# Reordering the hand-over from attention to the expert layer in a gated cross-attention and mixture-of-experts kernel

### Which function is being tuned?

```python
x = x + tanh(g_xattn[0]) * xattn(layernorm(x), ctx, ctx, mask, wq, bq, wk, bk, wv, bv, wo, bo)
# expert layer, on t = rows of layernorm(x)
logits = t @ Wr + br
gates  = max(softmax(logits)); idx = argmax(softmax(logits))
xn = layernorm(t) * ln_g + ln_b
h  = relu(xn @ W1[idx] + b1[idx])
y  = (h @ W2[idx] + b2[idx]) * gates
x  = x + tanh(g_ffn[0]) * y
```

### Which lines change?

It reorders instructions on four engines. On VectorE `first_table` moves into round 14 of the loop, `first_values` ahead of the last comparisons of `rank(0)`, routing of the last tiles behind the residual of tile z, and `logits(z)`, the ranks of tiles 11 to 14 and `gate(z)` ahead of the first weight copies. On TensorE `first_ids` moves from behind eight to behind four attention chunks, `ranks(1)` and `counts(1)` from behind the first `hidden` half to ahead of `first_bias`, two groups of three matmuls whose results nobody reads are added around `transpose_O(z)`, and the group ahead of slot 0 grows from five to eight. ScalarE and GpSimd get another order of the same operations.

```diff
-WARM = (6, 3, 4, 5)
+WARM = (6, 3, 4, 8)
@@ GpSimd
             gather(1)
+            rstd2(z)
             gather(2)
-            rstd2(z)
@@ ScalarE
             W1_copy(0, 0, 1)
+            gate_exp(y - 1)
             W1_copy(0, 1, 1)
-            gate_exp(y - 1)
             z_row(y)
+            W2_high(0, 0)
             gate_exp(y)
-            W2_high(0, 0)
+            x2_row(z)
+            W2_high(0, 1)
             e.wait_ge(g["dve_lnb"], 1)
             layer_in(0)
-            x2_row(z)
-            W2_high(0, 1)
+            z_row(z)
             layer_in(1)
-            z_row(z)
             gate_exp(z)
@@ VectorE, round 14 of the loop
                 if n == NT - 2:
-                    for _ in range(3):
-                        next(early)
+                    together(table, itertools.islice(early, 3))
@@ VectorE, behind the loop
+            first_values()
             e.wait_ge(g["pool_iota"], 1)
             e.wait_ge(g["pe_PT"], 3 * z)
-            together(itertools.islice(early, 5), itertools.islice(table, 5))
+            for _ in range(5):
+                next(early)
             resid(y)
-            together(early, table)
-            first_values()
+            for _ in early:
+                pass
             stats2(y)
...
             norm(z)
-            together(router(y - 1))
-            logits(y)
-            together(router(y))
...
+            together(router(y - 1))
             resid(z)
             stats2(z)
             gate(y - 1)
+            logits(y)
+            together(router(y))
             gate(y)
...
+            logits(z)
+            together(router(z), rank(1))
+            gate(z)
             e.wait_ge(g["dve_slot"], 1)
             regs(0)
...
-            logits(z)
-            together(router(z), rank(1))
             W2_low(0, 0)
             W2_low(0, 1)
-            gate(z)
             regs(1)
             W1_copies(1)
@@ TensorE
-            attend(z, range(8))
+            attend(z, range(4))
             first_ids()
-            attend(z, range(8, NC))
+            attend(z, range(4, NC))
             counts(0)
+            warm(WARM[1], pS[:, 3, :])
             transpose_O(z)
+            warm(WARM[1], pS[:, 3, :])
             project(z)
+            ranks(1)
+            counts(1)
+            warm(WARM[3], pS[:, 3, :])
             first_bias()
-            warm(WARM[3], pS[:, 3, :])
             transpose_z(0)
             hidden(0, 0)
             transpose_z(1)
-            ranks(1)
-            counts(1)
             hidden(0, 1)
```

### Where does the old version spend its time?

The page is one execution under the profiler, slowest core; times in us unless marked ns, Lnnn a source line. Parts: engine busy times, 40 slices in busy tenths (PEclk is TensorE's granted clock), DMA queues, the critical chain, the costliest instruction groups (busy, mean ns, idle before and its releaser), DMA issues.

```text
span 303.0 us, 7807 instructions
## 1 busy us (share of the span) xinstructions
PE 279.0 (92%) x2512; PEld 249.1 (82%) x2512; DVE 197.4 (65%) x670; ACT 166.2 (55%) x444; POOL 141.0 (47%) x266
## 2 busy tenths in 40 slices
PE   7899999999999999999876999999999999999960
PEld 3568897888888888887476998999888899889950
DVE  3579589999999999888748845664355433344530
ACT  3333566777777777665553744876438344534530
POOL 2435247778777765433834152485213433314230
PEclk9799999999999999999677999999999999999995
DMA  6999995110004555451330031311111111120320
GB/s 149 286 293 374 376 380 179 49 38 35 37 36 161 177 187 174 177 162 51 94 120 37 1 108 56 105 61 56 55 55 38 52 57 57 56 54 22 90 64 12
DMA packets 19855, 34.63 MB, mean 114 GB/s; under 512 B 2518, under 2 KB 14612, under 8 KB 19801
## 3 DMA queue, kind: packets, MB, share of 16 engines
q1 hardware_dynamic: 15513, 21.28, 21.5%
q0 software_dynamic: 4144, 12.62, 13.3%
q10 hardware_dynamic: 144, 0.07, 0.1%
HBM read 27.60 MB, written 6.75 MB: 113 GB/s over the span
## 4 chain that ended last, share of the span: by engine, by line
PE 78%; DVE 9%; issue 4%; DMA 2%; POOL 2%; ACT 1%; SPq 1%; DVEq 1%; POOLq 0%; ACTq 0%
PE pS L1815 21%; PE pB L1889 15%; PE pB L1591 10%; PE pB L1611 6%; PE pT L1501 6%; PE pA L1501 5%; PE pS L1545 3%; PE pA L1524 2%; PE pT L1524 2%; DMA cst<-in_consts_dram 2%; DVE mx L908 2%; PE pT L1621 2%; DVE Pb L916 1%; PE pS L1496 1%; PE pT L1860 1%
## 5 line engine op out<-in xcount | busy, mean ns | idle before, releaser
L1815 PE MATMUL pS<-znf,W1c 128*128 128x128 f32 x576 | 74.3, 284 | 4.7 <-DVE ticks L1268 3.0
L1815 PEld LDWEIGHTS pS<-znf,W1c 128*128 128x128 f32 x576 | 70.1, 199 | 8.1 <-issue 5.9
L1889 PE MATMUL pB<-W2p,hT 128*128 128x256 f32 x408 | 53.4, 285 | 0.4 <-POOL W2p L443 0.4
L1889 PEld LDWEIGHTS pB<-W2p,hT 128*128 128x128 f32 x408 | 49.6, 189 | 2.0 <-issue 1.2
L1280 DVE TENSOR_SCALAR hA<-pS,b1s 128x128 f32<-128x128 f32 x72 | 20.3, 344 | 46.1 <-PE pS L1815 43.4
L437 POOL DMA_INDIRECT out_dram<-yo,idxs x17 | 17.8, 1047 | 68.8 <-DVE yo L1308 58.0
L751 ACT ACTIVATE hA<-pS,b1s 128x128 f32<-128x128 f32 x72 | 20.6, 368 | 42.9 <-PE pS L1815 39.2
L1591 PEld LDWEIGHTS pB<-VB,PT 128*128 128x128 f32 (+1 forms) x320 | 38.1, 192 | 3.8 <-issue 3.8
L1591 PE MATMUL pB<-VB,PT 128*128 128x51 f32 (+1 forms) x320 | 39.7, 272 | 1.1 <-DVE xs L938 0.5
L613 ACT ACTIVATE Pb<-Pb 128x616 f32<-128x616 f32 x32 | 23.0, 717 | 19.8 <-DVE Pb L916 19.6
L420 POOL DMA_INDIRECT zin<-rows_dram,idxg x21 | 21.3, 1015 | 15.9 <-issue 11.2
(11 more groups left out here) (271 smaller groups left out, 501.5 us busy)
## 6 DMA issues: line engine op xcount, KB each, us to landing
W1s<-in_L_ffn_W_dram SPq DMA_DIRECT2D x8, 1024.0 KB, 10.2
W2s<-in_L_ffn_W_dram SPq DMA_DIRECT2D x8, 1024.0 KB, 11.3
rows_dram<-pay POOLq DMA_DIRECT2D x16, 260.0 KB, 3.0
xs<-in_x_dram SPq DMA_DIRECT2D x3, 512.0 KB, 7.6
W2s<-in_sel_dram SPq DMA_DIRECT2D x1, 385.0 KB
zin<-rows_dram,idxg POOLq DMA_INDIRECT x21, 3.4
out_dram<-yo,idxs POOLq DMA_INDIRECT x17
W1s<-in_L_xattn_wk_dram SPq DMA_DIRECT2D x1, 256.0 KB, 3.0
```

The source lines that it names most:

```text
L1815: t = e.matmul(pS[:, 2 * (s % 2) + n, 128 * c:128 * c + 128], W1c[k][n][:, 128 * c:128 * c + 128], znf[s % 2][:, 128 * k:128 * k + 128], s ...
L1889: t = e.matmul(o, hT[s % 2][a][:, 128 * c:128 * c + 128], W2p[b_][c // 2][:, D * (c % 2):D * (c % 2) + D], start=False, stop=(c == 7 and a ...
```

### How fast was the old version?

| what | before |
|---|---|
| median of three runs | 306.06 us (304.93 to 306.83) |
| profiled execution, its time | 304.93 us |
| profiled execution, its span | 303.0 us |
| TensorE busy | 279.0 us (92%) |
| VectorE busy | 197.4 us (65%) |
| ScalarE busy | 166.2 us (55%) |
| GpSimd busy | 141.0 us (47%) |
| chain that ended last | PE 78%, DVE 9%, issue 4% |
| granted clock, 144 to 145 us and 146 to 155 us | 1.00 and 0.50 |
| granted clock, 156 to 162 us, 163 to 165 us, 166 to 167 us | 1.00, 0.50, 1.00 |
| second `hidden` half of slot 0, clock 1.00 | 2.03 us |

### What happened to the run time?

The kernel now needs 1.4% more time.

| | before | after |
|---|---|---|
| median | 306.43 us (304.93 to 306.83, 4 runs) | 310.87 us (309.49 to 312.66, 4 runs) |
| ratio to before, with its 95% interval | | 1.0142 (1.0094 to 1.0192) |
| profiled execution, its time | 304.93 us | 310.29 us |
| profiled execution, its span | 303.0 us | 308.4 us |
| TensorE busy | 279.0 us | 281.2 us |

The change makes the kernel 1.4% slower. The forecast was 307.0 us, with a range up to 310.2 us, so the time lies above it.

What follows compares the result with a forecast made beforehand. TensorE was taken to bound the kernel, with the last chain passing through VectorE between 130 and 170 us. The terms summed to -0.7 to +4 us depending on the clock, likeliest +1.0, giving 307.0 us, range 303.8 to 310.2.

Steps and rivals of the forecast that it cites:

- The wait for the routing: TensorE behind the projection of tile z: `ranks(1)` needs the routing of tile y, so TensorE idles about 2.6 us.
- Seven more table steps in round 14: VectorE in the loop's round 14: +1.5 us up to the attention of tile z, about 0.4 us of it back.
- Tile z reaches its projection 1.1 us late: Projection of tile z: starts about 1.1 us later; at full clock it takes 1.1 instead of 2.13 us, making this even.
- The first hidden half ends 0.8 us late: Slot 0's first hidden half on TensorE: ends about 0.8 us later with the clock held, 2 to 4 us without.
- the case without: Full clock not held on TensorE up to slot 0: the first hidden half ends 2 to 4 us later.
- The wait for VectorE's tick: TensorE's 3.0 us wait ahead of slot 1's first hidden half: hardly shrinks, -0.3 us.
- The second slow stretch: TensorE's later half-clock stretch, 163 to 165 us before the change: worth 1.2 us, may or may not vanish.
- The sum: Whole kernel: -0.7 to +0.5 us with luck in the clock, +2 to +4 us without, likeliest +1.0 us.
- luck in the clock: Whole kernel, if TensorE gets the full clock: the sum is -0.7 to +0.5 us.
- The case without the clock: Whole kernel, without luck in TensorE's clock: the sum is +2 to +4 us.

### Why was the prediction too low?

The main cause of the slowdown, 1.0142 of before (1.0094 to 1.0192), is a new wait on TensorE. The calls that rank tiles 11 to 14 moved directly behind the projection of tile z, and VectorE now routes tile y, which these calls need, only behind that projection's residual, statistics and gate. TensorE stands still for 2.64 us, and the eight dummy matmuls behind the wait run at the half clock, 3.46 us. With the routing alone put back, the kernel took 306.28 us, 0.9978 of before. With only this pair of moves applied to the kernel before, it took 1.0112 of before (1.0050 to 1.0173), and with the ranks moved but the routing left early 0.9943.

In the profiled executions the changed kernel is 0.8 us late before the change acts; this is taken off below where it says so.

- *The wait for the routing, forecast at 2.6 us.* Right: 2.64 us in the trace, and 2.6 us in every kernel that kept both moves.
- *Seven more table steps in round 14 cost 1.5 us, and 0.4 us comes back.* The mechanism was right and both sizes were too large: round 14 grew by 0.95 us, since the steps fill the gaps between three dependent ones that stood there already, and 0.28 us came back up to tile z's normalised output. Putting the table back moved nothing that can be told apart (1.0137 beside 1.0142).
- *Tile z reaches its projection 1.1 us late, and the full clock makes this even, if the added dummies hold it.* They didn't hold it in the profiled execution: the clock fell at 146.7 us all the same and came back at 150.1 us, inside the projection, which took 1.47 us, beside 2.13 us before. The projection ended 1.2 us late, the 0.8 us taken off.
- *The first hidden half ends 0.8 us late with the clock held, 2 to 4 us without.* It ended 3.8 us late (4.6 us less 0.8): the case without. The half itself ran at full clock in 2.05 us, as forecast. The upper end of 4 was too low by the forecast's own terms: with the dummies and the half both at the half clock they add up to 1.1 + 2.6 + 1.25 = 5.0 us.
- *The wait for VectorE's tick shrinks by 0.3 us.* The tick is VectorE's sign that slot 1's weights are in place. This step failed, in its sign too. From the end of the first half to the start of slot 1 the kernel took 6.05 us instead of 5.59, 0.46 us more. The forecast had seen that the gate of tile z now waits for ScalarE and stands before the weight subtractions, but not what this pushes onto the path. Reading slot 0's expert number now stands between the gate and the subtractions, and 1.23 us pass there, where before it fell into a wait. The subtractions took 2.37 us instead of 1.28, because the gate now comes first and so GpSimd's two subtractions run beside them. With VectorE's old order put back in that place alone the stretch fell to 3.71 us and the kernel to 308.08 us, 1.0077 of before.
- *The second slow stretch may or may not vanish.* It stayed: the two halves behind the tick took 5.50 us before and after. They took 3.9 us in every kernel whose wait ahead of them was 1.5 to 1.7 us, and 5.5 to 6.1 us where it was 3.0 to 4.4 us.
- *The sum.* The likeliest case was put at +1.0 us, between -0.7 to +0.5 us with luck in the clock and +2 to +4 us without. This is the step that failed most. The clock was treated as luck, though the forecast itself had a wait of 2.6 us right ahead of the dummies. In the two profiled executions with a projection at full clock ahead of them, the eight dummies took 3.45 us behind the wait and 1.89 us without it; each of these is one execution. The case without the clock, at +4, and the tick at +0.46 instead of -0.3 would have given about 311 us, where 310.87 was measured.

The overlapping pairs of subtractions grew from 1.28 to 2.37 us on VectorE and from 2.52 to 3.09 us on GpSimd. The Trainium skill, in "SBUF — State Buffer", section "SBUF: two separate sides", says that a VectorE operation with two inputs in SBUF and a GpSimd operation that reads SBUF exclude each other, and that the one which starts second is blocked until the first has ended. The trace agrees: VectorE's second subtraction started at 164.6 us, beside GpSimd's first (164.41 to 165.83 us), and ended at 166.37 us, 1.76 us instead of 0.68. By an estimate from the traces it cost some 0.3 us on the path to the tick: reading slot 1's registers overlaps this subtraction, and by the distances of before the tick would have come at 165.98 us instead of 166.31.

### What carries over to other kernels?

Before a consumer is moved up in one engine's list, look for the place of its producer in the other's: here the move of the ranks gained 0.6% while the routing stood early, and lost 1.1% together with the late routing. What the late routing costs with the ranks left in their old place was not run. Price a new wait with the dummy or real matmuls behind it at the half clock, not with the wait alone: in the changed kernel 2.6 us of waiting cost 4.4 us, by one trace with the wait and one without. In the kernel before, where the dummies ran at the half clock anyway, the same wait cost 2.7 us of the same stretch. Reads of registers and subtractions that sat in an idle stretch come onto the path as soon as an operation with a late input is put ahead of them.

### What did the runs show of the hardware?

- In three profiles (the changed kernel, the one with the table put back and the one with VectorE's weight subtractions put back ahead of the gate) the granted clock was full in a TensorE wait of 2.6 us and half in the eight dummies behind it. At slot 1 the clock was at half in part or all of the first hidden half behind waits of 3.0 to 4.4 us (2.77 to 3.75 us for the half), and full behind waits of 1.5 to 1.7 us (2.02 us). The length of the wait alone does not decide: behind the wait of 1.5 us ahead of tile y's attention the clock was at half in the next four dummies in two profiles (the routing put back, and the subtractions put first), 1.60 and 1.83 us, and full in the changed kernel, 1.02 us. What decides between these is not shown.
- Nine dummy matmuls fewer changed nothing in the sum: 0.5 us up to the end of the projection and 1.2 us of dummies were saved, and a slower hidden half and transpose took 1.8 us. The Trainium skill, in "TensorE: Matmul & The Clock Gate", section "What's actually happening", says that the gate has two states, 1.2 and 2.4 GHz, and follows how busy the engine has been recently. The trace agrees on the two states: 3.45 to 3.48 us for eight matmuls of 512 columns at 0.50, and 1.89 us at 1.00.
- VectorE's subtraction of two SBUF tiles, 128x512, took 0.68 us alone (1.28 us from the start of the first to the end of the second), and 0.69 and 1.76 us beside GpSimd's, the second the one that overlapped fully.
